# A graph layer with two norms: the row offset of the last norm, made by one scalar_tensor_tensor or by a tensor_scalar per tile

### What does this kernel compute?

```python
msg = relu(x[src] + edge_attr)                      # 10000 edges, 512 features, f32
agg = segment_sum(msg, dst, num_segments=10000)
h = relu((x + agg) @ W1 + b1) @ W2 + b2
h = x + h
h = (h - h.mean(axis=0)) * rsqrt(h.var(axis=0) + 1e-5) * gamma + beta   # norm over the 10000 rows
u = x + h
out = (u - mean(u, axis=-1)) / sqrt(var(u, axis=-1) + 1e-5)             # norm over the 512 features of a row
```

### What does the change do?

`shift` of a pair has one column per tile. Before, one scalar_tensor_tensor takes both columns: (mean times -1) times rstd, with mean and rstd as tensor inputs. Now a tensor_scalar for each tile takes its one column of mean as the only tensor input, multiplies it by rstd given as a scalar per row, and by -1. The semaphore is raised by the last of them.

```diff
                 v.reciprocal(rstd[0:rows, t, 0:tiles], std[0:rows, t, 0:tiles]).then_inc(rstd_done, 1)
                 dve.wait_ge(rstd_done, q + 1)
-                v.scalar_tensor_tensor(shift[0:rows, t, 0:tiles], mean_var[0:rows, t % 2, 0:tiles, 0], -1.0,
-                                       rstd[0:rows, t, 0:tiles], ALU.mult, ALU.mult).then_inc(shift_done, 1)
+                for a in range(tiles):
+                    last = v.tensor_scalar(shift[0:rows, t, a:a + 1], mean_var[0:rows, t % 2, a, 0:1], rstd[0:rows, t, a:a + 1], -1.0,
+                                           ALU.mult, ALU.mult)
+                last.then_inc(shift_done, 1)
```

### Where does the old version spend its time?

The page is one execution under the profiler, slowest core; times in us unless marked ns, Lnnn a source line. Parts: engine busy times, 40 slices in busy tenths (PEclk is TensorE's granted clock), DMA queues, the critical chain, the costliest instruction groups (busy, mean ns, idle before and its releaser), DMA issues.

```text
span 912.8 us, 20144 instructions
## 1 busy us (share of the span) xinstructions
PE 743.8 (81%) x3747; PEld 556.3 (61%) x3748; DVE 657.9 (72%) x1227; ACT 369.4 (40%) x739; POOL 504.9 (55%) x583
## 2 busy tenths in 40 slices
PE   2299999999999999989888898766479730898995
PEld 1187888888888888877677686654169400222231
DVE  6257777677777777858877777664384499789887
ACT  2134544544545545444454444323243100444555
POOL 1345454555556656667567577767752599465200
PEclk8589999999999999989999989778578775789998
DMA  4564665665566746667676767778830300999896
GB/s 154 139 140 115 161 158 147 155 157 150 130 160 144 178 111 142 148 151 155 144 156 136 156 150 147 163 161 184 192 73 3 116 0 11 367 393 407 302 324 246
DMA packets 82213, 151.17 MB, mean 166 GB/s; under 512 B 8384, under 2 KB 8542, under 8 KB 82190
## 3 DMA queue, kind: packets, MB, share of 16 engines
q0 software_dynamic: 19296, 35.14, 24.8%
q1 hardware_dynamic: 39886, 74.58, 24.3%
q10 hardware_dynamic: 23008, 41.23, 14.5%
HBM read 122.05 MB, written 28.87 MB: 165 GB/s over the span
## 4 chain that ended last, share of the span: by engine, by line
issue 25%; PE 22%; DVE 13%; DMA 11%; POOLq 11%; POOL 10%; ACT 3%; ACTq 2%; DVEq 1%; SPq 1%
PE ps_o L749 11%; PE ps_z L739 6%; POOL idx L475 6%; POOLq L283 6%; DMA out_dram<-u_out 5%; DMA x_in<-in_x_dram 4%; POOL acc L490 3%; DVE stats L1065 3%; POOLq L475 3%; DVE zT_lo L935 2%; PE ps_turn L726 2%; DVE u_out L1058 2%; DMA mess<-in_x_dram,idx 2%; ACTq L283 2%; DVE x_in L925 1%
## 5 line engine op out<-in xcount | busy, mean ns | idle before, releaser
L479 POOL DMA_INDIRECT mess<-in_x_dram,idx x134 | 228.1, 1702 | 78.5 <-issue 73.6
L475 POOL COPY idx<-src_col 128x1 int32 x134 | 85.5, 638 | 167.6 <-DVE onehot L910 96.8
L935 DVE TENSOR_TENSOR zT_lo<-z_full,zT_hi 128x256 fp32r<-128x256 f32 (+1 forms) x160 | 81.5, 523 | 112.1 <-ACT zT_hi L595 112.1
L594 ACT ACTIVATE z_full<-ps_z,b_col 128x256 f32<-128x256 f32 (+1 forms) x160 | 75.3, 471 | 203.8 <-PE ps_z L739 178.6
L908 DVE SCALAR_TENSOR_TENSOR m_lo<-mess,m_hi 128x512 fp32r<-128x512 f32 x134 | 105.8, 789 | 70.1 <-ACT m_hi L571 69.8
L490 POOL TENSOR_TENSOR acc<-acc,sq 128x512 f32<-128x512 f32 (+1 forms) x79 | 118.4, 1498 | 57.3 <-ACT sq L601 54.1
L571 ACT ACTIVATE m_hi<-mess 128x512 fp32r<-128x512 f32 x134 | 83.6, 633 | 163.7 <-DMA mess<-in_x_dram,idx 147.3
L749 PE MATMUL ps_o<-w_hi,zT_hi 128*128 128x512 f32 x316 | 130.8, 414 | 4.2 <-DVE zT_lo L935 4.2
L716 PE MATMUL ps_sum<-m_hi,onehot 128*128 128x512 f32 x134 | 66.3, 495 | 80.8 <-DVE onehot L910 80.2
L749 PE MATMUL ps_o<-w_hi,zT_lo 128*128 128x512 f32 x316 | 124.3, 393 | 0.0
L749 PE MATMUL ps_o<-w_lo,zT_hi 128*128 128x512 f32 x316 | 124.2, 393 | 0.0
(11 more groups left out here) (159 smaller groups left out, 1188.0 us busy)
## 6 DMA issues: line engine op xcount, KB each, us to landing
mess<-in_edge_attr_dram SPq DMA_DIRECT2D x134, 256.0 KB, 2.7
x_in<-in_x_dram ACTq DMA_DIRECT2D x39, 512.0 KB
x_tail<-in_x_dram ACTq DMA_DIRECT2D x39, 512.0 KB, 5.4
out_dram<-u_out SPq DMA_DIRECT2D x39, 512.0 KB, 5.1
h_spilled<-store SPq DMA_DIRECT2D x16, 512.0 KB
store<-h_spilled SPq DMA_DIRECT2D x16, 512.0 KB, 8.2
mess<-in_x_dram,idx POOLq DMA_INDIRECT x134, 5.4
store<-in_L_gnn_W_dram SPq DMA_DIRECT2D x2, 1024.0 KB, 7.8
```

The lines of the kernel that those rows point to most:

```text
L475: nc.gpsimd.tensor_copy(idx[s][:], src_col[:, bass.ds(col, 1)]).then_inc(idx_copied, 1)
L479: nc.gpsimd.indirect_dma_start(out=mess[:, s, :], out_offset=None, in_=x, in_offset=bass.IndirectOffsetOnAxis(ap=idx[s][:, 0:1], axis=0), ...
L594: nc.scalar.activation(z_full[:, f % 2, 0:cols], ps_z[f % 2][:, 0:cols], ACT.Relu, bias=b1_col[:, f:f + 1])
L935: v.tensor_tensor(zT_lo[:, f, 0:cols], z_full[:, f % 2, 0:cols], zT_hi[:, f, 0:cols].bitcast(F32), ALU.subtract).then_inc(z_done, 1)
```

### How long did it take before?

| | |
|---|---|
| time, median of 3 runs | 917.45 us (915.0 to 917.6) |
| span of the profiled execution | 912.8 us |
| VectorE busy | 657.9 us (72%) |
| GpSimd busy | 504.9 us (55%) |
| ScalarE busy | 369.4 us (40%) |
| TensorE matmul busy | 743.8 us (81%) |

### Faster or slower?

Faster: a run takes 4.1% less time than it did.

The changed kernel takes 881.36 us (median of 4 runs, 877.45 to 881.99) where the kernel before took 917.53 us on the same chip (4 runs, 915.0 to 918.68): a ratio of 0.9593, with a 95% interval of 0.9567 to 0.9619. It is faster by 36.2 us. The profiled execution has a span of 879.7 us in place of 912.8.

A forecast was written before the change was run, and what follows sets the result against it. The prediction took VectorE to pace the last stage, its 39 pairs standing behind one long wait beside GpSimd. Its sum was 917.45 - 42.5 - 4 + 6 = 877 us, 8 times in 10 between 866 and 923.

The forecast's parts named there:

- the hold goes: Last stage, first pair: the two tensor_scalars run beside GpSimd, so the stage starts 42 us earlier; 42.5 us off in the sum.
- it stays ahead: Last stage: GpSimd needs 2.45 us a pair against VectorE's 3.57 us and so stays ahead of it.
- the transfers would keep their pace: Last stage: the transfers were expected to run at the same pace as before the change.
- the rule given for it: Last stage: GpSimd's stream holds up a VectorE instruction with two tensor inputs in SBUF, not one with a single tensor input.
- the reciprocal: Last stage, just ahead of the offset: one tensor input, 0.15 us beside GpSimd, taken as example of an instruction not held up.
- the sign of its rival: Middle stage: a tensor_scalar with one tensor and a row scalar took 1.93 us beside GpSimd's addition, its group's mean being 0.47.
- the rival: Last stage: the one-element form is held up too, the first until 773 us; 921 us in all; no separate chance given.
- 4 us for the later holds: Last stage, later pairs: instances held up lose another 8.8 us, mostly hidden behind transfers; 4 us off in the sum.
- 6 us for two instructions in place of one: Last stage: two tensor_scalars take 0.45 in place of 0.16 us, some 6 us over the 20 pairs where VectorE sets the pace.

### Why was the prediction right, and which step of it was not?

**The main cause.** The kernel before lost 42.65 us in one instruction: the scalar_tensor_tensor that makes the offset of the first pair started at 731.03 us and lasted until GpSimd's unbroken run of 44 column scalings ended (1.22 us each, from 719.84 us). Every later step of the last stage stood behind it in VectorE's queue. The changed kernel's two tensor_scalars take 0.33 us beside the same work of GpSimd. That this is the cause was shown from both sides: with the old instruction kept and pauses put into all of GpSimd's scaling, the kernel took 885.0 us in place of 917.8, and the instruction never lasted over 1.29 us; with the old form merely split into one instruction per tile it took 918.1 us, with a hold of 38 us.

**Right: the hold goes, and nothing new takes its place.** The prediction took 42.5 us off and came to 877 us; 881.4 us was measured. It had read from the trace that GpSimd needs 2.45 us a pair against 3.57 us for the whole stage, so that it stays ahead, and that the transfers would keep their pace. Both held: VectorE waited less than 1 us in all for GpSimd's scaling after the first store, and from the first store to the end the stage took 137.5 us before and 137.3 after.

**Wrong: the rule given for it.** The prediction said that an instruction with two tensor inputs in SBUF is held up by GpSimd's stream and one with a single tensor input is not, as the reciprocal. With the tensor_scalar of the change made two elements wide, still one tensor input and a row scalar, the first two lasted 39.4 us and the kernel took 922.1 us, a ratio of 1.0036 to the kernel before. So a tensor_scalar of two elements per row is held up just as the old form was, and the 79 of one element per row, none over 0.215 us, are not. The row that the prediction took as the sign of its rival, a tensor_scalar of 128 elements per row that took 1.93 us beside GpSimd in the middle stage, fits this; the rival failed only because the changed instruction has one element per row. In this step the forecast was right by luck: the change happened to be written with one element per row, which the rule did not ask for. The reciprocal, an operation of its own, could not show what a tensor_scalar does.

The Trainium skill, in "SBUF — State Buffer" under "Who interferes with whom", has VectorE share a pair of SBUF ports with GpSimd: an instruction with two SBUF inputs takes the second one through it, and `copy`, `cast` and `tensor_scalar` may use both ports for one tensor. The 38 us hold of the split old form and the 39.4 us hold of the wide tensor_scalar agree with it, and so does the reciprocal, which is none of the three and has one input, at 0.15 us. The Trainium skill also says there that whoever comes first has the ports for its whole instruction while the other waits. Short holds agree, as one of 1.27 us in a later stretch of the kernel before, but the long ones went on over far more than one instruction: 42.65 us at 1.22 us a tile are about 35 of GpSimd's, and here the measurement decides.

**Mis-sized: the saving at the start.** The prediction took 42.5 us off for the hold. Of the 42.3 us taken out of the instruction, 37.3 reached the first store. In the profiled execution TensorE ran the stage's first matmuls at a granted clock of 0.50 (1.2 GHz) where it had 1.00 (2.4 GHz) in the one of before, so VectorE came to the instruction 16.2 us after GpSimd's start in place of 11.2. (The prediction dated that start 721.06 us, from a row that left out the first tile; it was 719.84, and no term of its sum hangs on it.) Before, such a delay cost nothing, since the hold ended with GpSimd whenever VectorE came: the split old form also came to the instruction 16.0 us after GpSimd's start, and took the time of the kernel before. With the hold gone, what feeds the first pair sets the start of the stage. The lower clock did not come with the change: in the profiled execution of the split old form it was 0.50 at this place too. Why it stood lower in one execution than in another was not examined.

**Mis-sized, and cancelled: the small terms.** The prediction took off 4 us for the later holds and added 6 us for two instructions in place of one, at 0.45 us for the two over 20 pairs. Two take 0.33 us in place of 0.16, about 6.6 us over 39 pairs, and the later holds of 8.8 us in all are gone; in the 137.5 and 137.3 us after the first store neither shows. Both changed VectorE's work while the transfers were busy in nine tenths of the time for much of that stretch; that the transfers hid them is likely but was not tested.

### What carries over to other kernels?

A tiny instruction can be the costliest of a stage: look at the longest instance of a line, not at its mean, and see what ends together with it on the other engines. When GpSimd streams over SBUF for many instructions on end, a VectorE instruction with two SBUF inputs, or a tensor_scalar of two elements per row, may wait for all the rest of the stream. Make such scalars one element wide with a row scalar, or give GpSimd's loop a wait that really stops it. A wait that is already met when GpSimd comes to it does not help, and the pace has to cover the whole stream: with waits on VectorE's progress in the loop over GpSimd's first 22 pairs alone, a hold of 31.5 us came up over the later pairs, although GpSimd waits for each of those to come back from HBM (they had come by then), and only a third of the gain was left.

### What did the runs show of the hardware that was not expected?

A VectorE instruction that waits beside GpSimd can be passed over by dozens of GpSimd's instructions that follow each other without a pause: in the kernel before it stood through 35 of them (42.65 us), and in other runs to within 0.2 us of the end of the last tile of 128 rows. With a wait for VectorE in GpSimd's loop after each two tiles, the same instruction took at most 1.29 us.

That GpSimd's instructions follow each other at once is not enough for this. In a later stretch of the kernel before, the instruction came at the start of four tiles in a row and was through after the first:

```profile
843.15 4.97 POOL L525 TENSOR_TENSOR store<-store,bn_a 128x512 f32 x4 [1.31 <-DMA store<-h_spilled]
843.16 1.27 DVE L1040 SCALAR_TENSOR_TENSOR shift<-mean_var,rstd 128x2 f32<-128x2 f32 x1
```

Every hold that lasted to the end of a long stream began in its 10th to 14th tile; in the 2nd, 5th and 8th tile of a stream of 36 (the kernel with waits in the loop over GpSimd's first 22 pairs alone), the same instruction was through by the end of that tile (1.00 to 1.21 us). What makes the difference stays open.

One element more per row turned a tensor_scalar of 0.21 us into a hold of over 39 us, and the kernel's time from 881.4 to 922.1 us.
